# Embedding parts laid out by dimension, part and field, and ids loaded in a tile's first step

## What was changed

The bf16 parts and the remainder get the dimension as their outer index. The cast and the first subtraction read the gathered values, which stay in the order field, dimension, through a view in the order dimension, field. A transpose then reads 117 neighbouring elements of a partition. SyncE issues the load of the ids in the first chunk of a tile; it was in the second.

```diff
-        parts = sb("parts", [128, 3, FIELDS, DIM], bf16)
+        parts = sb("parts", [128, DIM, 3, FIELDS], bf16)
...
-        resid = sb("resid", [128, FIELDS, DIM], fp32)
+        resid = sb("resid", [128, DIM, FIELDS], fp32)
...
+        def emb_by_dim(s):
+
+            return emb[s][:, :, :].rearrange("p f d -> p d f")
...
+                    if c == 0 and more:
+
+                        load_ids((t[0], t[1] + 2), s, pair_cnt(t, GATHERED, GATHERED))
                     if c == 1 and more:
 
-                        load_ids((t[0], t[1] + 2), s, pair_cnt(t, GATHERED, GATHERED))
                         load_small((t[0], t[1] + 2), s)
...
-                                               parts[:, :, :, r * DR + n].rearrange("p a f -> p (a f)"), ident_b[:, :])
+                                               parts[:, r * DR + n, :, :].rearrange("p a f -> p (a f)"), ident_b[:, :])
...
-                    nc.scalar.copy(parts[:, 0, :, :], emb[s][:, :, :]).then_inc(parts_a, 1)
+                    nc.scalar.copy(parts[:, :, 0, :], emb_by_dim(s)).then_inc(parts_a, 1)
...
-                    nc.scalar.copy(parts[:, 1, :, :], resid[:, :, :]).then_inc(parts_a, 1)
+                    nc.scalar.copy(parts[:, :, 1, :], resid[:, :, :]).then_inc(parts_a, 1)
...
-                    nc.vector.tensor_tensor(resid[:, :, :], emb[s][:, :, :], parts[:, 0, :, :], ALU.subtract).then_inc(parts_b, 1)
+                    nc.vector.tensor_tensor(resid[:, :, :], emb_by_dim(s), parts[:, :, 0, :], ALU.subtract).then_inc(parts_b, 1)
...
-                    nc.vector.tensor_tensor(parts[:, 2, :, :], resid[:, :, :], parts[:, 1, :, :], ALU.subtract).then_inc(parts_b, 1)
+                    nc.vector.tensor_tensor(parts[:, :, 2, :], resid[:, :, :], parts[:, :, 1, :], ALU.subtract).then_inc(parts_b, 1)
```

## The computation

```python
e = jnp.stack([tbl_f[ids[:, f]] for f in range(39)], axis=1)   # 2048 x 39 x 16, fp32
x = e
for W in (W0, W1):
    inter = (x[:, :, None, :] * e[:, None, :, :]).reshape(B, -1, D)
    x = jnp.einsum('bid,hi->bhd', inter, W)
    outs.append(x.sum(axis=-1))
h = jnp.concatenate(outs + [dense_ctx], axis=1)
h = relu(h @ W_top1 + b_top1); h = relu(h @ W_top2 + b_top2)
y = h @ W_top3
```

## The kernel as it stood

| what | value |
|---|---|
| time, median of 3 runs (lowest to highest) | 879.61 us (879.17 to 879.89) |
| profiled execution: its time, its span | 880.34 us, 878.5 us |
| TensorE busy (matmul), share of the span | 828.7 us, 94% |
| VectorE, ScalarE, GpSimd busy | 687.9, 592.8, 543.6 us |
| share of TensorE in the chain that ended last | 84% |
| the cast that begins a tile's split, first and last start | 70.0 and 752.5 us, 15 steps of 45.5 us |
| 436 to 448 us (both blocks of transposes): TensorE, VectorE, ScalarE busy | 11.96, 7.49, 6.30 of 12 us |

### Its profile

The page is one execution under the profiler, slowest core; times in us unless marked ns, Lnnn a source line. Parts: engine busy times, 40 slices in busy tenths (PEclk is TensorE's granted clock), DMA queues, the critical chain, the costliest instruction groups (busy, mean ns, idle before and its releaser), DMA issues.

```text
span 878.5 us, 18727 instructions
## 1 busy us (share of the span) xinstructions
PE 828.7 (94%) x5936; PEld 705.8 (80%) x5936; DVE 687.9 (78%) x1141; ACT 592.8 (67%) x1110; POOL 543.6 (62%) x532
## 2 busy tenths in 40 slices
PE   3965889999999999999999999999999999999999
PEld 2754668888888888888888888888888888888876
DVE  3884979797979797978888787979797978798343
ACT  3433767676868676777777676767776768686464
POOL 6777877777676767676767677676767672000000
PEclk9785989999999999999999999999999999999999
DMA  6012112121212111111111111112121211014310
GB/s 229 9 25 35 26 15 35 20 34 19 32 21 32 21 29 24 24 27 24 27 24 27 27 27 24 29 21 32 18 34 18 33 18 27 14 25 116 98 44 0
DMA packets 111268, 29.91 MB, mean 34 GB/s; under 512 B 90761, under 2 KB 108919, under 8 KB 111104
## 3 DMA queue, kind: packets, MB, share of 16 engines
q1 hardware_dynamic: 94342, 25.16, 12.8%
q0 software_dynamic: 16896, 4.36, 5.8%
HBM read 15.28 MB, written 3.94 MB: 22 GB/s over the span
## 4 chain that ended last, share of the span: by engine, by line
PE 84%; DVE 7%; ACT 4%; issue 3%; DMA 1%; SPq 0%; ACTq 0%; DVEq 0%
PE p_x L480 10%; PE p_x L482 10%; PE p_x L481 10%; PE p_z L529 8%; PE p_sum L465 6%; PE p_sum L467 6%; PE p_g L519 4%; PE p_z L532 4%; PE p_g L520 4%; PE p_g L521 4%; PE p_misc L456 4%; PE p_xt L504 3%; PE p_xt L456 3%; DVE hot L931 2%; DVE resid L992 1%
## 5 line engine op out<-in xcount | busy, mean ns | idle before, releaser
L439 POOL DMA_INDIRECT emb<-in_tbl,ids x528 | 543.4, 1029 | 188.3 <-issue 157.3
L739 ACT ACTIVATE sq<-p_sum 128x512 f32<-128x512 f32 (+1 forms) x448 | 272.5, 616 | 60.0 <-PE p_sum L467 58.6
L1017 DVE TENSOR_TENSOR sq_lo<-sq,sq_hi 128x512 fp32r<-128x512 f32 x384 | 266.1, 701 | 48.0 <-ACT sq L739 36.7
L480 PE MATMUL p_x<-sq_hi,v_hi 128*128 128x512 f32 x384 | 182.1, 474 | 13.3 <-ACT x L761 10.8
L1007 DVE CAST sq_hi<-sq 128x512 fp32r<-128x512 f32 (+1 forms) x256 | 121.2, 473 | 50.2 <-ACT sq L739 47.8
L482 PE MATMUL p_x<-sq_lo,v_hi 128*128 128x512 f32 x384 | 153.2, 399 | 0.0
L481 PE MATMUL p_x<-sq_hi,v_lo 128*128 128x512 f32 x384 | 153.2, 399 | 0.0
L738 ACT ACTIVATE sq_hi<-p_sum 128x512 fp32r<-128x512 f32 x192 | 119.4, 622 | 41.0 <-PE p_sum L467 40.9
L771 ACT CAST g_hi<-p_g 128x640 fp32r<-128x640 f32 x128 | 91.2, 712 | 71.9 <-PE p_g L521 70.4
L465 PE MATMUL p_sum<-emb_t,sel 117*128 117x256 bf16 x448 | 127.6, 285 | 1.4 <-DVE emb_t L1036 0.9
L532 PE MATMUL p_z<-w,g_lo 128*128 128x128 f32 x624 | 126.6, 261 | 0.0
(11 more groups left out here) (134 smaller groups left out, 1149.3 us busy)
## 6 DMA issues: line engine op xcount, KB each, us to landing
bd<-en SPq DMA_DIRECT2D x512, 19.5 KB
emb<-in_tbl,ids POOLq DMA_INDIRECT x528
r_w<-in_w1t SPq DMA_DIRECT2D x1, 2496.0 KB, 11.3
z_dram<-g_hi SPq DMA_DIRECT2D x16, 64.0 KB
z_dram<-g_lo SPq DMA_DIRECT2D x16, 64.0 KB
z_dram<-z_sb SPq DMA_DIRECT2D x16, 64.0 KB, 1.6
t_top<-in_top SPq DMA_DIRECT2D x2, 512.0 KB, 4.3
z_hi<-z_dram SPq DMA_DIRECT2D x4, 256.0 KB, 3.5
```

The source lines that it names most:

```text
L439: nc.gpsimd.indirect_dma_start(out=emb[s][:, f, :], out_offset=None, in_=tables[f], in_offset=bass.IndirectOffsetOnAxis(ap=ids_sb[s][:, f: ...
L480: nc.tensor.matmul(p_x1[:, :], v_hi[:, k, :], sq_hi[slot][:, :], start=(k == 0), stop=False)
L739: nc.scalar.activation(sq[slot][0:rows, :], p_sum[step % 2][0:rows, :], ACT.Square).then_inc(sq_done, 1)
L1017: nc.vector.tensor_tensor(sq_lo[slot][:, :], sq[slot][:, :], sq_hi[slot][:, :], ALU.subtract).then_inc(lo_done, 1)
```

## A guess before measuring

The prediction took the tile loop to be bound by TensorE, busy throughout the transposes: 879.6 us, less 34 for faster loads, plus 2 for strided reads, gave 847.6, predicted as 848 us, with a range of 836 to 862 us.

## Measured

The edit saved 2.3% of the run time.

The changed kernel takes 859.06 us (858.49 to 861.86, 4 runs) against 879.75 us (879.17 to 880.63, 4 runs) before: a ratio of 0.977, 95% interval 0.976 to 0.978. It is 20.7 us faster. The profiled execution took 858.49 us, with a span of 856.7 us.

A forecast was written before the change was run, and what follows sets the result against it.

The forecast's parts named there:

- The gain: In the transposes on TensorE, loads of neighbouring elements save 1.05 us a block, 32 blocks, so 34 us leave the path.
- the allowance of 2 us for the strided reads: Cast and first subtraction, reading at a stride of 64 bytes once a tile, add 0.1 us a tile, 2 us.
- its way to a slower kernel: Strided reads taking three times as long put 3.0 us a tile before the copy TensorE awaits: 48 us, 894 us; slower 0.06.
- The step on the ids: GpSimd's gathers, 43.9 us a tile against about 43.4, would end too late without the earlier load, which removes 31.0 us of waits.

## Afterwards

### Why the prediction was right in direction and range, and where it was wrong

The measured time is 859 us; forecast were 848 us, with a range of 836 to 862 us. The direction held and the time lies near the upper end of the range.

**The main cause is the weight load of the transposes.** TensorE transposes a tile's embeddings in two blocks of eight transposes, and in a transpose the data is what is loaded. With elements in a row a load of 117 bf16 elements took 133 ns and not 314, and a block held TensorE for 0.42 to 0.46 us and not 1.55 to 1.75. A kernel with the new layout, whose transposes alone were put back to elements 32 bytes apart, took 895.46 us against 859.06 us with the change: the loads are worth 36.4 us. When ScalarE's cast and VectorE's first subtraction, which split the embeddings ahead of the transposes, read in a row in both kernels, they are worth 34.4 us (880.12 to 845.71), or 33.9 us from a kernel of the old layout that loads its ids early too (879.6). The kernels of 895.46 and 845.71 us take the elements in another order than the computation needs; they only price the two effects.

**The gain was forecast rightly, 34 us, and in part by luck.** It was summed as 32 blocks of 1.05 us, all of it on the path, because TensorE was busy in that stretch while the other engines had room. TensorE did set the pace: in one tile after the change it is busy for 43.14 of 44.71 us. But the forecast took the longer block, 1.76 us, for both, while the other lasts 1.55 us, and it took 0.09 us a transpose, while it is about 0.055 us. These two misses go opposite ways and cancel in part: a block gave 1.21 us, half of 2.42, which would be 38.7 us for 32 blocks. Of the 2.42 us, 2.2 to 2.3 us shortened the tile (45.92 to 43.65 us with reads in a row, 46.89 to 44.66 us with strided reads, means of 13 tiles). What kept the rest is not shown. Over the whole kernel the effect is 34 to 36 us.

**The step that failed is the allowance of 2 us for the strided reads.** The forecast put down 0.1 us a tile for the cast and the first subtraction, which read the gathered values 64 bytes apart after the change. They went from 0.71 and 0.80 us to 1.29 and 1.25 us. That is 1.02 us a tile together, and nearly all of it is on the path: ScalarE's second cast waits for VectorE's subtraction, a copy out of PSUM stands behind that cast in the same queue, and TensorE waits for the copy. When the reads alone were put in a row, TensorE's wait for the copy fell from 25.4 to 11.1 us and the time from 859.06 to 845.71 us. When the strided reads were there without the faster loads, the kernel was 15.3 us slower than before. So the cost is 13 to 16 us, not 2 (16 when the comparison starts from the kernel with early ids, 879.6 us), and that is the 11 us between forecast and measurement. How it divides between the cast and the subtraction was not tested. The forecast had named this very path, the reads and the copy behind them, as its way to a slower kernel, with the reads at three times their duration and 48 us on the path. The path was right; 1.6 to 1.8 times is what came, and the allowance in the sum had no row behind it. The time stayed in the range because the range reached 14 us above the forecast.

The Trainium skill ("SBUF — State Buffer", Door 1: The DMA port swizzle) says that SBUF has lines of 16 bytes and that accesses that cross to a new one pay a penalty. The traces are in line with it for three readers: TensorE's load at 32 bytes took 2.4 times as long (314 against 133 ns), ScalarE at 64 bytes 1.8 times (1292 against 729 ns), VectorE at 64 bytes 1.5 times (1249 against 811 ns). No run tried a stride in between, so that the limit lies at 16 bytes is not shown here.

**The step on the ids was wrong.** The forecast said that without the earlier load the gathers would end too late, since 43.9 us of gathers a tile stood against a tile of 43.4 us. With the layout changed and the ids loaded as late as before, the kernel took 860.62 us, and from the third tile's cast to the last it needed 580.7 us against 580.6. With the old layout and the earlier ids it took 879.6 us, no change. The 31 us that GpSimd had waited for ids were room in an engine ahead of the loop: before the change a tile's last gather ended 20.4 us ahead of the cast that reads it. With the shorter tile the gathers, begun one after the other, ended 10.3 us ahead, in every tile from the fourth on, wherever the ids were loaded. Their time is not a fixed price either: with the reads in a row they kept up with a tile of 43.65 us, 12.8 us ahead of the cast.

What stays open is 1 to 2 us: the profiled executions differ by that much ahead of the third tile, where TensorE's granted clock rises from 0.50 (the lower level, 1.2 GHz) to 1.00 (the upper, 2.4 GHz) at times that differ from run to run. No experiment isolated it.

### What to carry to other kernels

When a layout is changed so that one engine reads in a row, look where the stride goes; here it moved to the engines that read the data ahead of it. Price that side with the same care, from a measured strided row of the same engine if there is one, and follow the queue behind it: here a subtraction on VectorE delayed a copy on ScalarE that TensorE waited for. A wait of an engine that runs ahead of the loop is worth little unless the next consumer waits for that engine: here an earlier load alone cut GpSimd's 31 us of waits for ids to 21.5 us, and the time stayed the same.

### What the runs showed of the hardware that was not expected

- A bf16 load of 117 columns in a row, at an offset of 234 bytes from one to the next, lets eight transposes follow each other at about 0.055 us: eight loads last 0.52 us in all, the single one 0.133 us, so seven steps take 0.39 us.
- GpSimd's gather instructions took 1058, 1061 and 1056 ns on average in the three kernels with strided reads, and 1029, 1029 and 1030 ns in the three without. Over 528 of them that is about 15 us of GpSimd's time. In the changed kernel the gathers that began during VectorE's two subtractions in one tile took 1.38 and 1.52 us, while the shortest take 0.94 us. What couples them was not tested, and in none of the six kernels did a cast in the loop wait for a gather.
- In the kernels with the faster loads and the strided reads the gathers waited for 2.3 and 2.7 us in all, and yet ran at the loop's pace: each tile's last gather ended 10.3 us ahead of its cast, to within 0.1 us from the fourth tile to the last. With the reads in a row it was 12.8 us, as steadily, at a tile of 43.65 us. Gathers of a fixed length would drift away from the loop; what holds them at that distance was not tested.
- Writing the parts in runs of 39 elements cost next to nothing: with reads in a row the cast took 729 ns, and 714 ns into one long row.
